# First group norm taken tile by tile, with the second unit of queries made from the first pair's weights

## The edit

The first norm goes through the four tiles one by one. Its group mean comes straight from the statistics by a matmul, ScalarE makes the squared deviations, and epsilon enters by a matmul. The input weights for keys, values and pair 0 are loaded in two halves between the tiles. TensorE's order for unit 0 is now high products, low-pixel products, low-weight products of a tile, with means and variances of later tiles in between, and more warm-up products around the first ones. Unit 1 is the second half of the tokens for pair 0. The weights of the other pairs are scaled and split on GpSimd and ScalarE, one pair in the head and two in the steps; the core weights' splits and two loads come later. The second norm loses two small operations of VectorE for each tile.

```diff
...
-    CORE_WEIGHTS_AT = {(0, 3): 0, (1, 1): 1, (1, 3): 2}
+    CORE_WEIGHTS_AT = {(2, 3): 0, (3, 0): 1, (3, 3): 2}
+    QUERY_WEIGHTS_SCALED_AT, QUERY_WEIGHTS_HIGH_AT, QUERY_WEIGHTS_LOW_AT = (
+        {(0, 2): 1, (1, 0): 2}, {(0, 3): 1, (1, 1): 2}, {(1, 0): 1, (1, 3): 2})
+    UNIT_ORDER = [(0, 0), (0, 1)] + [(p, 0) for p in range(1, PAIRS)] + [(p, 1) for p in range(1, PAIRS)]
...
-    WARM_BEFORE_MEAN, WARM_BEFORE_VARIANCE, WARM_BEFORE_PRODUCTS = (12, 4), 4, 2
+    WARM_FIRST, WARM_BESIDE_NORM = 12, (2, 3, 2, 2, 2)
...
-        n1, n2 = Norm("n1", [(0, 2), (2, 4)]), Norm("n2", [(0, 1), (1, 2), (2, 3), (3, 4)])
-        wq_hi, wq_lo = sem("wq_hi"), sem("wq_lo")
+        n1, n2 = Norm("n1", [(0, 1), (1, 2), (2, 3), (3, 4)]), Norm("n2", [(0, 1), (1, 2), (2, 3), (3, 4)])
...
-            return u % PAIRS, u // PAIRS
+            return UNIT_ORDER[u]
...
+            load_x(0)
+            load_x(1)
+            load_weights(0)
+            load_x(2)
+            load_x(3)
+            load_weights(1)
...
+                if s == 6:
+                    sp.wait_ge(core_lo, len(CORE_WEIGHTS_AT))
+                    sp.dma_start(first_raw, first_w).then_inc(first_loaded, 16)
+                if s == 4:
+                    sp.wait_ge(wq_lo, PAIRS - 1)
+                    sp.dma_start(wo_raw[:], out_w).then_inc(wo_loaded, 16)
...
-                pool.wait_ge(norm.var_kept, b + 1)
-                pool.tensor_tensor(norm.rstd[:, t], norm.gvar[:, t], neg_half[:, t], ALU.pow
+                pool.wait_ge(norm.vsum_done, b + 1)
+                pool.tensor_tensor(norm.rstd[:, t], norm.vsum[:, t], neg_half[:, t], ALU.pow
...
+            def query_weights_scaled(q):
+                pool.tensor_tensor(wq_raw[:, q], wq_raw[:, q], n1.rstd[:].rearrange("p (t n) -> p t n", n=1).to_broadcast(
+                    [P, CT, P]), ALU.mult).then_inc(wq_scaled, 1)
+            def query_weights_low(q):
+                pool.wait_ge(wq_hi, q + 1)
+                pool.tensor_tensor(wql[:, q], wq_raw[:, q], wqh[:, q].bitcast(F32), ALU.subtract).then_inc(wq_lo, 1)
...
+            for c in range(CT - 1):
+                centre(n1, c, centred)
+                inverse_deviation(n1, c)
+                centred_low(n1, c, centred)
+            inverse_deviation(n1, CT - 1)
+            centre(n1, CT - 1, centred)
+            centred_low(n1, CT - 1, centred)
+            pool.wait_ge(wq_loaded, 16)
+            pool.wait_ge(n1.rstd_done, CT)
+            query_weights_scaled(0)
...
+            query_weights_low(0)
...
+            def spread(norm, c):
+                act.wait_ge(norm.mean_kept, c + 1)
+                act.activation(norm.spread[:, c, :], norm.stats[:, c, :, 1], ACT.Square, bias=norm.neg_mean[:, c:c + 1]
+                               ).then_inc(norm.spread_done, 1)
+            def query_weights_high(q):
+                act.wait_ge(wq_scaled, q + 1)
+                hi(wqh[:, q], wq_raw[:, q], wq_hi)
+            spread(n1, 0)
             centred_high(n1, 0)
...
+            query_weights_high(0)
...
-                pe.wait_ge(norm.msum_done, b + 1)
-                pe.matmul(bank[:, 0:t.stop - t.start], neg_avg[:], norm.msum[:, t], start=True, stop=True
+                pe.wait_ge(norm.stat_done, t.stop * HALVES)
+                pe.matmul(norm_columns(norm, b, bank), neg_avg[:], norm.stats[:, t, :, 1], start=True, stop=True
...
+                pe.matmul(cols, avg_var[:], eps_part[:, 0:(t.stop - t.start) * PARTS], start=True, stop=False)
+                pe.matmul(cols, avg_var[:], norm.stats[:, t, :, 2], start=False, stop=False)
...
+            def high_products(c):
+                pe.wait_ge(n1.w_hi, c + 1)
+                pe.wait_ge(n1.high_done, 2 * c + 1)
+                pe.matmul(kv_bank[0], kvqh[:, c, 0:P], xh[:, c, half(0)], start=(c == 0), stop=False)
+                pe.matmul(q0_bank, kvqh[:, c, P:2 * P], xh[:, c, half(0)], start=(c == 0), stop=False)
+                pe.wait_ge(n1.high_done, 2 * c + 2)
+                pe.matmul(kv_bank[1], kvqh[:, c, 0:P], xh[:, c, half(1)], start=(c == 0), stop=False)
+            def low_weight_products(c):
+                pe.wait_ge(n1.w_lo, c + 1)
...
+            def low_pixel_products(c):
+                pe.wait_ge(n1.low_dve, c + 1)
...
+                pe.wait_ge(n1.low_pool, c + 1)
+                pe.matmul(kv_bank[1], kvqh[:, c, 0:P], xl[:, c, half(1)], start=False, stop=False)
+            def last_tile_products(c):
+                pe.wait_ge(n1.high_done, 2 * c + 2)
+                pe.wait_ge(n1.low_dve, c + 1)
+                pe.wait_ge(n1.w_hi, c + 1)
+                pe.matmul(q0_bank, kvqh[:, c, P:2 * P], xh[:, c, half(0)], start=False, stop=False)
+                pe.matmul(kv_bank[0], kvqh[:, c, 0:P], xh[:, c, half(0)], start=False, stop=False)
+                pe.matmul(q0_bank, kvqh[:, c, P:2 * P], xl[:, c, half(0)], start=False, stop=False)
+                pe.matmul(kv_bank[0], kvqh[:, c, 0:P], xl[:, c, half(0)], start=False, stop=False)
+                pe.matmul(kv_bank[1], kvqh[:, c, 0:P], xh[:, c, half(1)], start=False, stop=False)
+                pe.wait_ge(n1.w_lo, c + 1)
+                pe.matmul(q0_bank, kvql[:, c, P:2 * P], xh[:, c, half(0)], start=False, stop=True).then_inc(ring_made, 1)
+                pe.matmul(kv_bank[0], kvql[:, c, 0:P], xh[:, c, half(0)], start=False, stop=True).then_inc(kv_made, 1)
+                pe.matmul(kv_bank[1], kvql[:, c, 0:P], xh[:, c, half(1)], start=False, stop=False)
+                pe.wait_ge(n1.low_pool, c + 1)
+                pe.matmul(kv_bank[1], kvqh[:, c, 0:P], xl[:, c, half(1)], start=False, stop=True).then_inc(kv_made, 1)
+            def first_mean(c):
+                group_mean(n1, c, ob[:, 0, :])
+                variance_within(n1, c, ob[:, 1, :])
+            def first_variance(c):
+                group_variance(n1, c, ob[:, 1, :])
+            q0_bank = ring_bank(("queries", 0))
             pe.wait_ge(ones_ready, 1)
-            warm_up(WARM_BEFORE_MEAN[0], st_bank[3])
-            pe.wait_ge(consts_ready, 8)
-            group_mean(n1, 0, ob[:, 0, :])
-            variance_within(n1, 0, ob[:, 1, :])
-            warm_up(WARM_BEFORE_VARIANCE, st_bank[3])
-            group_variance(n1, 0, ob[:, 1, :])
-            warm_up(WARM_BEFORE_MEAN[1], st_bank[3])
-            pe.wait_ge(n1.mean_kept, 1)
-            group_mean(n1, 1, ob[:, 0, :])
-            pe.wait_ge(n1.vsum_done, 1)
-            variance_within(n1, 1, ob[:, 1, :])
-            warm_up(WARM_BEFORE_PRODUCTS, st_bank[3])
-            for c in range(CT):
-                pe.wait_ge(n1.w_lo, c + 1)
-                pe.wait_ge(n1.low_dve, c + 1)
-                if c == CT - 1:
-                    queries_tile(0, c)
-                keys_values_tile(0, c)
-                if c == 0:
-                    group_variance(n1, 1, ob[:, 1, :])
-                if c < CT - 1:
-                    queries_tile(0, c)
-                pe.wait_ge(n1.low_pool, c + 1)
-                keys_values_tile(1, c)
+            warm_up(WARM_FIRST, st_bank[3])
+            pe.wait_ge(consts_ready, 9)
+            pe.wait_ge(avg_ready, 2)
+            first_mean(0)
+            warm_up(WARM_BESIDE_NORM[0], st_bank[3])
+            first_variance(0)
+            warm_up(WARM_BESIDE_NORM[1], st_bank[3])
+            pe.wait_ge(n1.stat_done, 3)
+            warm_up(WARM_BESIDE_NORM[2], st_bank[3])
+            first_mean(1)
+            warm_up(WARM_BESIDE_NORM[3], st_bank[3])
+            first_variance(1)
+            warm_up(WARM_BESIDE_NORM[4], st_bank[3])
+            high_products(0)
+            low_pixel_products(0)
+            first_mean(2)
+            low_weight_products(0)
+            high_products(1)
+            first_variance(2)
+            first_mean(3)
+            low_pixel_products(1)
+            low_weight_products(1)
+            first_variance(3)
+            high_products(2)
+            low_pixel_products(2)
+            low_weight_products(2)
+            last_tile_products(3)
             for kind, *item in head:
                 if kind == "tile":
                     u, c = item
-                    if u == 1:
-                        pe.wait_ge(wq_lo, c + 1)
+                    if u == 2 and c == 0:
+                        pe.wait_ge(wq_lo, 1)
                     queries_tile(u, c)
...
-                    pe.wait_ge(o_lo, PAIRS)
+                    pe.wait_ge(o_lo, PAIRS + 1)
...
-                t = norm.batches[b]
+                n = t.stop - t.start
                 dve.wait_ge(norm.mean_made, b + 1)
-                dve.tensor_copy(norm.neg_mean[:, t], bank[:, 0:t.stop - t.start]).then_inc(norm.mean_kept, 1)
+                dve.tensor_reduce(norm.neg_mean[:, t], norm_columns(norm, b, bank).rearrange("p (c q) -> p c q", q=PARTS),
+                                  AX.X, ALU.add).then_inc(norm.mean_kept, 1)
+                if norm is n1:
+                    return
```

(156 more changed lines are left out.)

9 lines of the change are left out of this document (1 added, 8 removed).

## The program it belongs to

```python
def layer0(x):
    rx = tokens(gn(x))                                  # group norm, 32 groups of 16 channels
    q = einsum('bnd,hkd->bnhk', rx, query_proj)
    k, v = rx @ key_proj, rx @ value_proj
    attn = softmax(einsum('bnhk,bmk->bnhm', q, k), axis=-1)
    o = einsum('bnhm,bmv->bnhv', attn, v)
    return einsum('bnhv,dhv->bnd', o, out_proj)
def layer1(x):
    weight = einsum('pqhw,op,qi->oihw', core_tensor, last_factor, first_factor)
    return conv3x3(gn(x), weight) + bias
x = x + layer0(x)
x = x + layer1(x)
```

## Where the time went without the edit

| what | value |
|---|---|
| time, median of three runs | 294.22 us |
| the profiled execution's own time | 292.71 us |
| its span on the slowest core (core 4) | 290.9 us |
| spans of the other cores | 288.2 to 290.7 us |
| TensorE busy | 280.0 us, 96% of the span |
| VectorE, ScalarE, GpSimd busy | 212.8, 170.3, 155.4 us |
| chain that ended last: TensorE, VectorE, DMA | 87%, 7%, 3% |

### Profiler output for the unedited kernel

The page is one execution under the profiler, slowest core; times in us unless marked ns, Lnnn a source line. Parts: engine busy times, 40 slices in busy tenths (PEclk is TensorE's granted clock), DMA queues, the critical chain, the costliest instruction groups (busy, mean ns, idle before and its releaser), DMA issues.

```text
span 290.9 us, 3698 instructions; the slowest of 8 cores (288.2 to 290.9 us)
## 1 busy us (share of the span) xinstructions
PE 280.0 (96%) x1225; PEld 228.9 (79%) x1225; DVE 212.8 (73%) x345; ACT 170.3 (59%) x208; POOL 155.4 (53%) x136
## 2 busy tenths in 40 slices
PE   7799999999999999999999999999999999989994
PEld 5577877878888888888888878888888888767893
DVE  1887899898768868985995887578766959575053
ACT  1484576676857767776775767555544884124001
POOL 5394357776625575772866566284343798041001
PEclk9759999999999999999999999999999999999999
DMA  6990130022004005002310400220000000000034
GB/s 166 305 296 0 32 80 0 3 67 62 19 25 104 18 1 127 3 19 54 74 21 2 126 1 21 70 59 21 0 1 18 1 20 0 0 0 3 0 146 145
DMA packets 14371, 15.35 MB, mean 53 GB/s; under 512 B 7952, under 2 KB 8976, under 8 KB 14224
## 3 DMA queue, kind: packets, MB, share of 16 engines
q1 hardware_dynamic: 14080, 14.85, 19.3%
q10 hardware_dynamic: 272, 0.26, 0.3%
HBM read 7.41 MB, written 2.13 MB: 33 GB/s over the span
## 4 chain that ended last, share of the span: by engine, by line
PE 87%; DVE 7%; DMA 3%; issue 1%; ACT 1%; SPq 0%; DVEq 0%
PE ring L762 10%; PE st L773 10%; PE st L780 10%; PE ob L799 9%; PE ob L795 9%; PE ob L796 9%; PE ring L277 4%; PE ring L278 4%; PE ring L279 4%; DMA x<-x 2%; DVE pl L1031 2%; PE st L831 2%; DVE nmax L1106 1%; PE st L277 1%; PE st L1016 1%; PE st L278 1%
## 5 line engine op out<-in xcount | busy, mean ns | idle before, releaser
L506 POOL TENSOR_TENSOR pl<-pf,ph 128x512 fp32r<-128x512 f32 x64 | 84.9, 1330 | 71.4 <-ACT ph L638 69.3
L1106 DVE TENSOR_REDUCE nmax<-ring 128x1 f32<-128x512 f32 x120 | 80.0, 683 | 19.0 <-PE ring L762 17.6
L638 ACT ACTIVATE ph<-st 128x1024 fp32r<-128x1024 f32 x64 | 65.6, 1025 | 35.9 <-PE ob L799 35.9
L635 ACT ACTIVATE pf<-st 128x1024 f32<-128x1024 f32 x64 | 65.8, 1028 | 19.5 <-PE st L780 13.1
L1031 DVE TENSOR_TENSOR pl<-pf,ph 128x512 fp32r<-128x512 f32 x64 | 69.6, 1089 | 0.7 <-ACT ph L638 0.3
L773 PE MATMUL st<-qa,ka 128*128 128x512 f32 x128 | 51.0, 398 | 0.0
L780 PE MATMUL st<-qb,kb 65*128 65x512 f32 x128 | 50.9, 397 | 0.0
L799 PE MATMUL ob<-pl,v 128*128 128x512 f32 x128 | 50.4, 394 | 0.4 <-DVE pl L1031 0.4
L795 PE MATMUL ob<-ph,v 128*128 128x512 f32 x128 | 50.6, 395 | 0.0
L796 PE MATMUL ob<-ph,v 128*128 128x512 f32 x128 | 50.2, 392 | 0.0
L762 PE MATMUL ring<-ka,qa 128*128 128x512 f32 x120 | 48.8, 410 | 1.2 <-DVE nmax L1106 1.2
(11 more groups left out here) (198 smaller groups left out, 384.1 us busy)
## 6 DMA issues: line engine op xcount, KB each, us to landing
qa<-qs SPq DMA_DIRECT2D x28, 128.0 KB, 2.9
x<-x SPq DMA_DIRECT2D x4, 512.0 KB, 7.1
qb<-qs SPq DMA_DIRECT2D x14, 128.0 KB, 2.5
rbc<-bounce SPq DMA_DIRECT2D x14, 128.0 KB, 3.4
out<-x SPq DMA_DIRECT2D x7, 256.0 KB, 2.2
wo_raw<-out_w SPq DMA_DIRECT2D x1, 1024.0 KB, 15.8
pf<-query_w SPq DMA_DIRECT2D x1, 768.0 KB, 12.5
core_raw<-core_w SPq DMA_DIRECT2D x1, 576.0 KB, 13.7
```

The costliest lines, as they stand in the source:

```text
L506: pool.tensor_tensor(pl[:, g % 2, cols], pf[:, g % 2, cols], ph[:, g % 2, cols].bitcast(F32), ALU.subtract).then_inc(low_pool, 1)
L635: act.activation(pf[:, g % 2, :], scores, ACT.Exp).then_inc(exp_full, 1)
L638: act.activation(ph[:, g % 2, :], scores, ACT.Exp).then_inc(exp_hi, 1)
L1106: dve.tensor_reduce(nmax2[:, t, j:j + 1], ring_bank(item), AX.X, ALU.max, negate=True).then_inc(max_read, 1)
```

## A guess before measuring

The prediction took the head's chain up to the first scores as the bound, with TensorE full afterwards. It summed 294.2 - 3.0 + 0.5 - 0.3 = 291.4 us and predicted 291.3 us, range 288.2 to 294.4.

## Measured

Change in run time: +1.4%.

The changed kernel takes 298.18 us (median; 297.07 us the lowest) against 294.25 us before: a ratio of 1.0135, with a 95% interval of 1.008 to 1.019. It is slower, where 291.3 us was forecast. The medians take in every execution, while the ratios leave out those in which half of the chip ran at a lower clock throughout or that took over 1.5% longer than the same kernel's fastest.

What follows compares the result with a forecast made beforehand.

Steps and rivals of the forecast that it cites:

- Whatever the head gives up is kept to the end: From 60 to 250 us TensorE is busy 189.11 of 190 us, so time saved in the first 36 us stays saved.
- The head gains 3.0 us: In the first 36 us, products start at about 11.5 us and the first maximum comes at about 24.5 us, 3 us earlier.
- mostly at 2.4 GHz: In the head, products from about 11.5 us run mostly at full clock, with warm-up products in the gaps.
- From the first maximum to the first score, 8.28 us stay: End of the head: VectorE's eight reductions and the row of maxima set this stretch, so its 8.28 us do not change.
- 0.5 us given back, 0.3 us gained: GpSimd work meeting early steps and the projection's wait at step (12, 2) cost 0.5 us; the second norm returns perhaps 0.3.
- The strongest way to slower: In the head, the clock falls and later tiles' means wait behind half-speed products: first maximum 2 us later, 296 us.

## Afterwards

### Why the prediction was wrong

The main cause is the place of one transfer. The change moves the load of the output weights, 1 MB, from the head to the start of subunit 4 (of 16; 47 to 50 us after the first score), on the queue that also carries each pair's queries to where the scores read them (the spread queries) and the row of maxima. On the slowest core a 2 KB row then took 6.7 us to land, TensorE stood still for 1.62 and 1.36 us, and its granted clock fell to 1.2 GHz behind the waits. With this load moved one subunit later, and nothing else, the ratio to the kernel before went from 1.0135 to 0.9953, 1.8% or some 5 us. With the load moved to subunit 4 in the kernel before, and nothing else, the ratio was 1.0062.

Point by point:

- **"Whatever the head gives up is kept to the end."** This step failed. It took the stretch from 60 to 250 us as unchanged, because TensorE was busy there for 189.11 of 190 us. But the change put a transfer into that stretch, and the sum gave it no term. On the changed kernel's slowest core TensorE is busy for 186.44 us there. The profile before had the numbers for a warning: 1024 KB at the 305 GB/s of its busiest slice is 3.4 us (an estimate). On core 4 the last of the spread queries was issued at 87.40 us and took 3.0 us to land, and the product in the place of the one that later waited started at 93.35 us, so about 3 us were to spare.
- **The head gains 3.0 us.** Products were to start at 11.5 us instead of 15.52, TensorE was to wait about 2 us for the third and fourth tiles, and the first maximum was to come at 24.5 us instead of 27.48. The start was right: products started at 10.60 to 11.76 us on the eight cores. What came of it was not. From the first product to the first maximum 14.2 to 14.8 us passed on the six cores that kept the clock and 16.8 and 17.5 us on the two others, against 13.0 us in the forecast and 10.9 to 12.0 us before. So the first maximum came at 26.51 us on average over the cores, where it came at 26.46 us before. TensorE waited 0.85 us (five cores) to 2.61 us (core 5) for statistics, and nine products of unit 1's queries now stand ahead of the first maximum where three stood, six more at 0.23 us each. The forecast started from the latest of the eight cores before (27.48 us) and ended earlier than the best core after (24.81 us). But the time is that of the slowest core: the first score comes at 32.39 us on the best core and at 36.80 us on the worst, against 33.66 to 35.76 us before, 1.3 us shorter and 1.0 us longer. With the load out of the way, the rest of the change measured 1.06 us faster (292.09 against 293.15 us), not 2.8 us.
- **Products "mostly at 2.4 GHz".** This was true on six cores of eight. Core 5 fell to 1.2 GHz at about 16 us, after a wait of 1.15 us for the third tile's statistics, and core 4 at about 18 us, after waits of 0.85 us for the fourth tile's and 0.44 us for low weights. With six warm-up products ahead of the third and fourth tiles' means no core of the profiled execution fell there, and the kernel, with the load one subunit later, took 291.1 us instead of 292.09; the intervals of the two overlap, so how much of the missing head gain this is stays open.
- **From the first maximum to the first score, 8.28 us stay.** Nearly right: it was 7.56 to 7.58 us on all eight cores, 0.7 us shorter, and this is all that the first score gained on average (34.08 us, before 34.75).
- **0.5 us given back, 0.3 us gained.** Work moved to GpSimd and an output projection that waits for a fifth unit were to cost 0.5 us, the second norm's shorter chain to return 0.3 us. Neither could be seen. With the load one subunit later TensorE is busy on the eight cores for 30.00 of 30 us from 80 to 110 us, and for 89.64 to 90.00 of 90 us from 140 to 230 us. From the first score to the end the cores take 254.3 to 256.1 us, before 254.3 to 255.6 us.
- **The strongest way to slower** was named as the clock falling in the head, with the first maximum 2 us later, at 296 us. It happened on two cores (first maximum at 28.57 and 29.22 us), but it was the smaller part: on the slowest core the first score came 1.0 us later than on the slowest core before, and the stretch behind it took 5.3 us more. Without the late transfer, and with the head as changed, the kernel took 293.02 us, a ratio of 0.9973, though two of its ten executions took 296.16 and 296.84 us, each held by one core, and by what is not shown. Core 4, with nearly as late a head, waited only 0.4 us for transfers there, so the two losses do not bring each other about.

How much of the late load's cost is order in one queue, and how much is the sharing of the DMA engines, stays open. With the load issued from ScalarE's queue at the same step, the spread queries took 6.4 to 8.2 us to land, no less than behind it on SyncE's queue (6.7 to 7.5 us), and TensorE still waited up to 1.98 us, yet the kernel took 293.66 us. A load in smaller pieces was not tried.

### What to carry to other kernels

When a change moves a transfer, price it where it lands: list the transfers behind it on the same queue with their deadlines, and compare its bytes over the measured rate with their slack. Here the same transfer cost 1.8% more at subunit 4 than one subunit later. A start that comes earlier is not yet a gain: products began 3.9 us earlier on average over the cores, and the first maximum no earlier. With eight cores under one time, forecast the slowest core: here the best core's head became 1.3 us shorter and the worst core's 1.0 us longer.

### What the runs showed of the hardware

Small transfers took longer to land beside a 1 MB load. On the eight cores of the changed kernel the median of four 128 KB transfers was 6.7 to 7.5 us, against 2.3 to 3.9 us without the load, and a 2 KB transfer took 3.1 to 6.7 us, against 1.9 us. With the load on another engine's queue it was 6.4 to 8.2 us and 2.6 to 6.0 us. The Trainium skill, DMA: Bandwidth & Descriptors, section Queues, rings and completion order, says that each DMA engine consumes the descriptors of a ring in order. The times behind the load on one queue agree with it, but those beside it on another queue are nearly as long, so they do not show what the order in a ring adds.

The granted clock fell to half after short waits. On the changed kernel's slowest core it fell at about 101.4 us, after two waits of 1.62 and 1.36 us, and matmuls of 512 columns took 0.63 instead of 0.40 us until 104.9 us. In the head, waits of 0.85 and 0.44 us were followed by a fall on core 4 and not on core 3, with the same program.
